# Adaln attention and MoE, one core: later batches' first norm moved to ScalarE, gate signs moved to GpSimd

### What is the reference?

```python
# x (4, 256, 256); c (4, 256); 16 query heads, 4 key heads of 128; 64 experts, top 6, capacity 32
mod = (silu(c) @ wmod).reshape(4, 6, 1, 256)
sa, ca, ga, sb, cb, gb = (mod[:, i] for i in range(6))
ga = (2 * (ga >= 0) - 1) * maximum(abs(ga), 0.25)
gb = (2 * (gb >= 0) - 1) * maximum(abs(gb), 0.25)
h = layernorm(x) * (1 + ca) + sa            # the first norm and its modulation
x = x + ga * attention(h)                   # rope, causal window of 129, softmax, wo
h = layernorm(x) * (1 + cb) + sb
x = x + gb * (moe(h) + shared_expert(h))    # out
```

### What does the change do?

ScalarE now writes the normalised rows of batches 1 to 3 as x times scale plus bias, with scale the inverse root and bias minus the mean times it; GpSimd works out that bias in two small operations more. ScalarE also modulates the transposed rows, and copies the modulation's products out of the bank. The signs and sizes of the gates are worked out by GpSimd from that copy in SBUF, in five operations per gate, behind the first batch's last `normalise` and ahead of its `h_cur` copy for batch 1. VectorE keeps none of this, save for the statistics and batch 0's own norm. The trip of the modulation rows through DRAM now starts behind the signs.

```diff
--- before.py
+++ after.py
@@ -209,6 +209,7 @@
         first_mv = sb("first_mv", [P, TT, 2])
         first_var = sb("first_var", [P, TT])
         first_rstd = sb("first_rstd", [P, TT])
+        first_bias = sb("first_bias", [P, TT])
         mv = sb("mv", [P, BT, 2])[:]
         var = sb("var", [P, BT])[:]
         half = sb("half", [P, BT])
@@ -248,7 +249,7 @@
         mod_stored, row_stored, out_stored = sem("mod_stored"), sem("row_stored"), sem("out_stored")
         ce_ready, silu_c, mod_mm, modt_mm, mod_rows, modt_ready = (
             sem("ce_ready"), sem("silu_c"), sem("mod_mm"), sem("modt_mm"), sem("mod_rows"), sem("modt_ready"))
-        pre_step = sem("pre_step")
+        pre_step, sign_step, bias1, mod_taken = sem("pre_step"), sem("sign_step"), sem("bias1"), sem("mod_taken")
         zero_ready, sentinels = sem("zero_ready"), sem("sentinels")
         var1, rstd1, xn_ready, xt_full, xt_free = (sem("var1"), sem("rstd1"), sem("xn_ready"), sem("xt_full"),
                                                   sem("xt_free"))
@@ -379,7 +380,8 @@
                 load_down(u, g)
 
 
-            sp.wait_ge(mod_rows, 4)
+            sp.wait_ge(mod_taken, 2)
+            sp.wait_ge(mod_rows, 2)
             sp.dma_start(mod_d, modr_s).then_inc(mod_stored, 16)
             sp.wait_ge(mod_stored, 16)
             sp.dma_start(mod_s[:], mod_d[0, :].partition_broadcast(P)).then_inc(in_modrow, 16)
@@ -440,6 +442,30 @@
                 pool.wait_ge(var1, b + 1)
                 tiles = slice(b * BT, (b + 1) * BT)
                 nc.gpsimd.tensor_tensor(first_rstd[:, tiles], first_var[:, tiles], half[:], ALU.pow).then_inc(rstd1, 1)
+                if b > 0:
+                    pool.wait_ge(rstd1, b + 1)
+                    nc.gpsimd.tensor_tensor(first_bias[:, tiles], first_mv[:, tiles, 0], first_rstd[:, tiles],
+                                            ALU.mult).then_inc(bias1, 1)
+                    pool.wait_ge(bias1, 2 * b - 1)
+                    nc.gpsimd.tensor_scalar(first_bias[:, tiles], first_bias[:, tiles], -1.0, None, ALU.mult)\
+                      .then_inc(bias1, 1)
+
+            def gate_signs(m):
+
+                pool.wait_ge(mod_taken, m + 1)
+                need(pool, mod_rows, m)
+                step = Steps(pool, sign_step, 4 * m)
+                gate = modr_s[:, 3 * D * m:3 * D * m + D]
+                sign, size = modq_s[:, 0], modq_s[:, 1]
+                step.done(nc.gpsimd.tensor_scalar(sign, gate, 0.0, 2.0, ALU.is_ge, ALU.mult))
+                step.wait()
+                step.done(nc.gpsimd.tensor_scalar(sign, sign, -1.0, None, ALU.add))
+                step.wait()
+                step.done(nc.gpsimd.tensor_tensor(size, gate, sign, ALU.mult))
+                step.wait()
+                step.done(nc.gpsimd.tensor_scalar(size, size, 0.25, None, ALU.max))
+                step.wait()
+                nc.gpsimd.tensor_tensor(gate, size, sign, ALU.mult).then_inc(mod_rows, 1)
 
             def split_low(k, cols=slice(None)):
 
@@ -507,6 +533,9 @@
                 if not tail:
                     first_norm(3)
                 normalise(b, 3)
+                if not tail:
+                    gate_signs(0)
+                    gate_signs(1)
 
             row_step(0, False)
             with pool.Fori(1, BATCH - 1) as b:
@@ -599,6 +628,31 @@
                 nc.scalar.activation(eg_s[0:SM[m], m % 2], post[0:SM[m], 0:SEQ], ACT.Tanh, scale=0.5)\
                   .then_inc(eg_ready, 1)
 
+            def first_apply(b):
+                act.wait_ge(bias1, 2 * b)
+                act.wait_ge(xt_full, b)
+                for t in range(b * BT, b * BT + BT):
+                    last = nc.scalar.activation(xn_s[:, t % BT, :], x_s[:, t, :], ACT.Identity,
+                                                bias=first_bias[:, t:t + 1], scale=first_rstd[:, t:t + 1])
+                last.then_inc(xn_ready, 1)
+
+            def first_take(b):
+                act.wait_ge(xt_full, b + 1)
+                xt = post[:].rearrange("p (c s) -> p c s", c=DC)
+                for c in range(DC):
+                    last = nc.scalar.activation(h_all[:, c, b * SEQ:(b + 1) * SEQ], xt[:, c], ACT.Identity,
+                                                bias=modt_s[:, 0, c, b:b + 1], scale=modt_s[:, 1, c, b:b + 1])
+                last.then_inc(xt_free, 1)
+
+            def take_modulation(m):
+                act.wait_ge(mod_mm, m + 1)
+                if m == 0:
+                    last = nc.scalar.activation(modr_s[:, 0:2 * D], post[0:BATCH, :], ACT.Copy)
+                else:
+                    nc.scalar.activation(modr_s[:, 2 * D:3 * D], post[0:BATCH, 0:D], ACT.Identity, bias=1.0)
+                    last = nc.scalar.activation(modr_s[:, 3 * D:4 * D], post[0:BATCH, D:2 * D], ACT.Copy)
+                last.then_inc(mod_taken, 1)
+
             def row_step(b, tail, shared=True):
                 swap(b, 0)
                 swap(b, 1)
@@ -613,12 +667,17 @@
                 swap(b, 4)
                 exps(b, 0)
                 swap(b, 5)
+                if not tail:
+                    first_apply(1)
                 exps(b, 1)
                 exps(b, 2)
                 swap(b, 6)
                 if not tail:
+                    take_modulation(0)
                     split_high(5)
                 swap(b, 7)
+                if not tail:
+                    first_take(1)
                 if tail:
                     router_exp(b - 1)
                 if tail and shared:
@@ -628,6 +687,8 @@
                     split_high(6)
                 exps(b, 4)
                 exps(b, 5)
+                if not tail:
+                    take_modulation(1)
                 if tail and shared:
                     shared_tanh(b - 1, 1)
                 swap(b, 8)
@@ -642,6 +703,8 @@
                     split_high(7)
                 exps(b, 8)
                 take_probs(b, 1)
+                if not tail:
+                    first_apply(2)
                 exps(b, 9)
                 exps(b, 10)
                 take_mix(b, 1)
@@ -651,8 +714,12 @@
                 take_probs(b, 2)
                 take_mix(b, 2)
                 if not tail:
+                    first_take(2)
+                    first_apply(3)
                     split_high(9)
                 take_probs(b, 3)
+                if not tail:
+                    first_take(3)
                 take_mix(b, 3)
 
             split_high(CH_K)
@@ -753,21 +820,11 @@
                 dve.wait_ge(in_x0 if b == 0 else in_x, 16)
                 norm_stats(pre, b * BT, var1, first_mv[:, b * BT:(b + 1) * BT], first_var[:, b * BT:(b + 1) * BT])
 
-            def first_apply(b):
-                dve.wait_ge(rstd1, b + 1)
+            def first_apply():
+                dve.wait_ge(rstd1, 1)
                 for t in range(BT):
-                    last = norm_apply(xn_s[:, t, :], b * BT, t, first_mv[:, b * BT:(b + 1) * BT],
-                                      first_rstd[:, b * BT:(b + 1) * BT])
+                    last = norm_apply(xn_s[:, t, :], 0, t, first_mv[:, 0:BT], first_rstd[:, 0:BT])
                 last.then_inc(xn_ready, 1)
-
-            def first_take(b):
-                dve.wait_ge(xt_full, b + 1)
-                xt = post[:].rearrange("p (c s) -> p c s", c=DC)
-                row = h_all[:, :, b * SEQ:(b + 1) * SEQ]
-                for c in range(DC):
-                    last = V.tensor_scalar(row[:, c], xt[:, c], modt_s[:, 1, c, b:b + 1], modt_s[:, 0, c, b:b + 1],
-                                           ALU.mult, ALU.add)
-                last.then_inc(xt_free, 1)
 
             def first_h():
 
@@ -782,27 +839,8 @@
                     last = V.tensor_tensor(h_cur[:, 1, c], xt[c], h_cur[:, 0, c].bitcast(F32), ALU.subtract)
                 last.then_inc(h_ready, 1)
 
-            def take_modulation(m):
-
-                dve.wait_ge(mod_mm, m + 1)
-                if m == 0:
-                    V.tensor_copy(modr_s[:, D:2 * D], post[0:BATCH, D:2 * D]).then_inc(mod_rows, 1)
-                else:
-                    V.tensor_scalar(modr_s[:, 2 * D:3 * D], post[0:BATCH, 0:D], 1.0, None, ALU.add)\
-                     .then_inc(mod_rows, 1)
-                src, at = (post[0:BATCH, 0:D], 0) if m == 0 else (post[0:BATCH, D:2 * D], 3 * D)
-                sign, size = modq_s[:, 0], modq_s[:, 1]
-                pre.done(V.tensor_scalar(sign, src, 0.0, 2.0, ALU.is_ge, ALU.mult))
-                pre.wait()
-                pre.done(V.tensor_scalar(sign, sign, -1.0, None, ALU.add))
-                pre.wait()
-                pre.done(V.tensor_tensor(size, src, sign, ALU.mult))
-                pre.wait()
-                V.scalar_tensor_tensor(modr_s[:, at:at + D], size, 0.25, sign, ALU.max, ALU.mult)\
-                 .then_inc(mod_rows, 1)
-
             first_stats(0)
-            first_apply(0)
+            first_apply()
 
             dve.wait_ge(modt_mm, 1)
```

(17 more changed lines are left out.)

### What did one profiled run look like?

One profiled execution on the slowest core, in us unless ns is written; L12 is line 12 of the kernel. 1 busy time (PEld: TensorE's weight loads), 2 busy tenths in 40 slices (PEclk: granted clock), 3 DMA queues, 4 the chain that ended last, 5 costly groups with the idle time before them and its releaser, 6 DMA issues.

```text
span 393.1 us, 7680 instructions
## 1 busy us (share of the span) xinstructions
PE 365.6 (93%) x2647; PEld 295.7 (75%) x2647; DVE 270.1 (69%) x572; ACT 195.0 (50%) x562; POOL 171.7 (44%) x146
## 2 busy tenths in 40 slices
PE   8889899898999999899999999799997899999994
PEld 4766677697887899788889979588875466666663
DVE  3889788968877775887677598867588553443344
ACT  3755966343866724386672448756311233333330
POOL 2688763526846242684524279633101722210003
PEclk8999999999999999999999999899999899999998
DMA  7990001000000001000000100494687599999943
GB/s 260 385 345 5 2 0 57 0 3 0 3 0 3 32 2 53 0 0 0 17 16 0 56 0 3 153 378 182 258 297 285 171 384 369 355 358 353 358 129 108
DMA packets 21044, 52.86 MB, mean 134 GB/s; under 512 B 3124, under 2 KB 10004, under 8 KB 21016
## 3 DMA queue, kind: packets, MB, share of 16 engines
q1 hardware_dynamic: 19288, 49.22, 35.5%
q0 software_dynamic: 768, 2.62, 2.2%
q10 hardware_dynamic: 960, 0.66, 0.6%
HBM read 50.11 MB, written 2.38 MB: 134 GB/s over the span
## 4 chain that ended last, share of the span: by engine, by line
PE 53%; DVE 24%; ACT 9%; issue 7%; POOL 3%; DMA 1%; DVEq 0%; ACTq 0%; SPq 0%; POOLq 0%
PE bank L1380 9%; PE bank L1577 7%; PE bank L1308 6%; PE bank L1618 5%; PE bank L1365 5%; ACT area L573 4%; PE bank L1399 3%; PE bank L1338 3%; DVE mixing L857 3%; DVE split_s L863 2%; PE bank L1632 2%; PE bank L1354 2%; DVE area L822 2%; DVE nmax L835 2%; DVE weights L816 2%
## 5 line engine op out<-in xcount | busy, mean ns | idle before, releaser
L573 ACT ACTIVATE area<-bank,nmax 128x128 f32<-128x128 f32 (+1 forms) x128 | 52.3, 421 | 27.0 <-DVE nmax L835 26.5
L1308 PE MATMUL bank<-h_cur,weights 128*128 128x256 f32 x456 | 62.6, 289 | 2.5 <-DVE mixing L851 1.0
L1308 PEld LDWEIGHTS bank<-h_cur,weights 128*128 128x128 f32 x456 | 57.0, 190 | 7.8 <-DVE mixing L851 2.9
L473 POOL TENSOR_TENSOR area<-area,rinv 128x512 f32<-128x512 f32 x32 | 37.2, 1181 | 44.9 <-DVE rinv L841 44.9
L460 POOL TENSOR_TENSOR rotation<-rotation 128x512 f32<-128x512 f32 x24 | 31.9, 1334 | 56.1 <-ACT rotation L550 55.6
L1380 PE MATMUL bank<-weights,split_s 128*128 128x256 f32 x384 | 50.1, 285 | 2.4 <-DVE split_s L863 2.2
L1380 PEld LDWEIGHTS bank<-weights,split_s 128*128 128x128 f32 x384 | 47.2, 191 | 4.8 <-issue 4.2
L835 DVE TENSOR_REDUCE nmax<-bank 128x2 f32<-128x512 f32 (+1 forms) x48 | 32.4, 681 | 10.4 <-PE bank L1338 8.6
L1365 PE MATMUL bank<-mixing 128*128 128x512 f32 x144 | 38.3, 411 | 0.3 <-DVE mixing L857 0.3
L822 DVE TENSOR_TENSOR area<-bank,rotation 128x512 f32<-128x512 f32 x40 | 27.4, 684 | 13.4 <-PE bank L1308 12.4
L525 POOL DMA_INDIRECT area<-rows_d,tok_i x16 | 16.7, 1041 | 43.9 <-DVE w_slot L1188 27.2
(11 more groups left out here) (158 smaller groups left out, 686.6 us busy)
## 6 DMA issues: line engine op xcount, KB each, us to landing
slots<-in_w_gate SPq DMA_DIRECT2D x11, 704.0 KB, 10.1
slots<-in_w_up SPq DMA_DIRECT2D x11, 704.0 KB, 12.1
slots<-in_w_down_a SPq DMA_DIRECT2D x11, 512.0 KB, 12.1
slots<-in_w_down_b SPq DMA_DIRECT2D x22, 96.0 KB, 13.4
rotation<-in_w_gate SPq DMA_DIRECT2D x3, 704.0 KB, 11.0
rotation<-in_w_up SPq DMA_DIRECT2D x3, 704.0 KB, 12.5
slots<-in_wq SPq DMA_DIRECT2D x4, 512.0 KB, 10.4
slots<-in_wo SPq DMA_DIRECT2D x4, 512.0 KB, 10.4
```

Of the source, the lines that this page charges most:

```text
L473: nc.gpsimd.tensor_tensor(probs, probs, rinv[:, g % 2, GROUP:].unsqueeze(2).to_broadcast([P, GROUP, P]), ALU.mult).then_inc(norm_far, 1)
L573: last = nc.scalar.activation(dst[:, g % 2, h, :], scores[:, n * w:(n + 1) * w], ACT.Exp, bias=nmax[:, g % 2, col:col + 1], accum_out=psum ...
L1308: last = mm(dst[:, i * SEQ:(i + 1) * SEQ], by_feature(k)[:, u, c, h * HD:(h + 1) * HD], h_cur[:, v, c, :], start=(c == u == v == 0), stop= ...
```

### How fast was the old version?

| | before |
|---|---|
| median of 3 runs | 392.8 us (392.56 to 393.91) |
| profiled execution, own time | 394.92 us |
| its span | 393.1 us |
| granted TensorE clock, mean | 0.983 of full speed |
| busy: PE, DVE, ACT, POOL | 365.6, 270.1, 195.0, 171.7 us |
| first row step, from its first score product to TensorE's first projection of batch 1 | 25.37 to 81.09 us |
| VectorE's row copies `xn_s` for batches 1, 2, 3 (pairs) | 1.09, 2.18, 0.72 us |
| VectorE's modulation of the transposed rows (pairs) | 0.98, 0.98, 0.99 us |
| VectorE in the modulation rows and signs | 33.54 to 36.55 us, and 56.39 to 58.33 us |
| chain that ended last, shares: PE, DVE, ACT, POOL | 53%, 24%, 9%, 3% |

### Did it help?

Change in run time: +1.2%.

With the change the kernel takes 397.87 us (median of 4 runs, 397.25 to 398.74) against 393.33 us before in the same comparison: a ratio of 1.0118, with a 95% interval of 1.0089 to 1.0147. It is slower, by 3.5 to 5.8 us.

What follows compares the result with a forecast made beforehand. GpSimd was to bound batch 1's start: 67.3 + 0.2 + 2.6 + 6 + 0.7 + 0.2 + 1.3 to 2.0 gives 78.3 to 79.0 us; 81.1 less 78.7 gains about 2.4, counted as 1.9. Forecast 390.9 us, range 388.6 to 394.0.

Steps and rivals of the forecast that it cites:

- VectorE's list holds TensorE up in the first row step, and about 12 us taken off it let TensorE end near 77.5 us: First row step: about 2.3 us of TensorE's gaps close, last inverse moves from 69.6 to about 67.3 us.
- ScalarE has room for the work: First row step: ScalarE can take row copies, modulations and gate work that leave VectorE; no separate cost was given.
- GpSimd, not VectorE, then sets the start of batch 1: End of first row step: GpSimd has batch 1's operand ready at 78.3 to 79.0 us; gain about 2.4 us.
- Ten operations of 256 columns take 0.4 to 0.7 us each, together 6 us: GpSimd's gate operations between the last normalising and batch 1's copy: 0.4 to 0.7 us with a step wait each.
- The last normalising takes 2.6 us, as before: GpSimd after the last inverse: 2.6 us in the sum, a normalising of 512 columns taking about 1.3 us.
- A later start of batch 1 costs what it is late: After the first row step: later batches and the experts' stream shift along with batch 1; no clock loss was counted.
- Small operations on GpSimd at 1.2 us each with their waits, batch 1 near 84.5 us, 396.2 us: Strongest way to the other side: high fixed cost makes the signs take 12 us; slower by over 0.3% had 0.18.
- The modulation rows' trip through DRAM doesn't bind: First batch: the trip starts near 76 us and the residual needs it near 89 us.

### Why was the prediction wrong?

The main cause of the slowdown is the gates' signs on GpSimd: ten operations that took 10.1 us between the last normalising of batch 0 and the copy of batch 1 that TensorE waits for. TensorE, done with the first row step at 77.1 us in place of 81.1, waited 6.13 us and began batch 1 at 83.25 us, 2.16 us later than before; then the clock that had fallen in the wait cost 1.6 us more. With the same signs placed earlier on GpSimd, and nothing else changed, the kernel took 391.03 us in place of 397.87. With the signs' part alone (the modulation copied out by ScalarE, the signs on GpSimd in the same place) it took 396.6 us, with the norms' part alone 392.12 us; the kernel before took 392.85 us beside these runs, and 393.33 beside the whole change.

- **VectorE's list holds TensorE up in the first row step, and about 12 us taken off it let TensorE end near 77.5 us.** Right in both sizes: the last inverse came at 67.23 us (67.3 was forecast), and TensorE was done at 77.1 us. But the parts don't add up as the sum of 12 us has it: with only the modulation rows and signs off VectorE the inverse came at 66.33 us, with only the norms off it at 69.02, against 69.55 before.
- **ScalarE has room for the work.** Right over the row step, not in each stretch. With the norms' part alone batch 1 began 1.92 us earlier. But with the whole change ScalarE was busy 8.88 of the 9 us from 36 us on, TensorE waited 0.38 us for its modulated rows there, and the last inverse came 0.9 us later than with the norms left on VectorE.
- **GpSimd, not VectorE, then sets the start of batch 1.** Right: the trace has TensorE wait 6.13 us for the copy by GpSimd.
- **Ten operations of 256 columns take 0.4 to 0.7 us each, together 6 us.** This is the step that failed. The size came from a copy of 512 columns (0.67 us), and the six operations with a constant aren't like it: they took 0.84 to 0.86 us for 256 columns (0.84 with VectorE idle), more than the copy of 512, and 1.07 and 1.09 us at the head of a gate, where one operation compares and multiplies. Those with two tensors took 0.71 us with VectorE idle and up to 1.20 us beside it. With 0.07 to 0.09 us for each step and 0.52 us once, that is 10.1 us, 4.1 over the estimate.
- **The last normalising takes 2.6 us, as before.** Mis-sized: it took 3.52 us, since VectorE's next step with two operands in SBUF moved up beside it (the one at 68.06 us took 2.06 us, its like at 72.48 us 1.23). With the signs' part alone, where the row copies still stood between, it took 2.59 us, as before; with the norms' part alone, where they don't, 3.52 us. 67.5 + 3.5 + 10.1 + 2.2 for the copy gives 83.3 us, where the trace has 83.25 and the forecast had 78.7.
- **A later start of batch 1 costs what it is late.** Left out: TensorE's clock fell while it idled. Behind the 6.13 us wait the granted clock was 0.50 until 87 us, and 24 matmuls took 4.75 us and not 3.13. With the wait filled by 22 matmuls that nobody reads they took 3.13 us, batch 2 began 1.56 us earlier, and the kernel took 396.0 us.
- **Small operations on GpSimd at 1.2 us each with their waits, batch 1 near 84.5 us, 396.2 us.** This was named as the strongest way to the other side, with 0.18 for slower. This mechanism is what happened, at 1.0 us each, with the longer normalising and the clock's loss on top: batch 1 began at 83.25 us, and the kernel took 397.87. It should have had the larger chance.
- **The modulation rows' trip through DRAM doesn't bind.** Right: it was issued at 81.19 us, 5 us later than forecast, and VectorE's residual at 93.88 us waited for TensorE alone.

2.16 us of late start and 1.6 us of clock make 3.8, and batches 2 and 3 begin 3.72 and 3.69 us late. The times give 3.5 to 5.8 us, which holds this; whether anything beyond the 3.8 us is lost in the experts, the runs don't tell.

### What carries over to other kernels?

Before work goes to an engine that is half idle, find the next thing on that engine that somebody waits for, and put the work behind it or into a gap well ahead of it: with the same ten operations behind the last normalising the kernel was 4.5 us slower than before, with them in the gaps ahead of it 1.7 us faster. Even there they gained nothing that shows: with the norms moved alone and the signs left on VectorE, batch 1 began within 0.14 us of the same time. Size an operation on GpSimd by a row of the same kind (one with a constant, with two tensors, or a copy), not by the nearest in length, and add what VectorE's operations with two operands in SBUF, standing beside it, will cost either engine. Look at the receiving engine stretch by stretch: ScalarE, half busy on the average, was full for the nine microseconds from 36 us on. When a wait of TensorE grows to several microseconds, count its clock as well: 1.6 us here on a wait of 6.1.

### What did the hardware show that was not expected?

- GpSimd's operations with a constant on 4 partitions by 256 columns took 0.84 to 1.09 us in the changed kernel, its copy of 128 by 512 0.60 us. On 128 partitions by 2 columns the two kinds took 0.22 us (constant) and 0.19 us (two tensors), so the cost lies in the columns: (0.84 - 0.22) / 254 gives an estimate of 2.4 ns per column, and (0.71 - 0.19) / 254 one of 2.0 ns for two tensors. For two tensors the Trainium skill, "GPSIMD Engine Reference", section 2.1 on instruction dispatch, gives a floor of about 2.5 cycles per element, which at the 1.2 GHz that its section 1 gives is an estimate of 2.1 ns; the trace's 2.0 ns is close to it.
- VectorE and GpSimd hold each other up. A multiplication of 128 by 512 by VectorE took 2.74 us instead of 0.69 when it came into a row of GpSimd operations, and two multiplications of GpSimd took 3.52 us beside two of VectorE's, where such a pair took 2.03 us elsewhere in the same kernel. The Trainium skill, "SBUF — State Buffer", in the section on SBUF's two separate sides, calls the port pair of the two engines an exclusive lock, taken for a whole instruction by GpSimd's operations and by VectorE's with two SBUF inputs; the durations agree, though here VectorE's operation waited out more than one of GpSimd's: the last operation of the first gate, which ended at 59.54 us, and both halves of the normalising, which ended at 61.54 us; its own end came at 62.08.
- Behind the shorter wait of 4.36 us (with the signs' part alone) the granted clock was 0.50, too, and the block took 5.31 us, longer than the 4.75 us behind the wait of 6.13 us: in both traces the clock was back at 1.00 only near 87 us, and here the block had begun 1.2 us earlier. So in these two runs the shorter wait lost more to the clock.
